# The second attention's weighings issued two at a time, with four buffers of probabilities in place of six

**Profiler page.** One profiled execution on the slowest core, in us unless ns is written; L12 is line 12 of the kernel. 1 busy time (PEld: TensorE's weight loads), 2 busy tenths in 40 slices (PEclk: granted clock), 3 DMA queues, 4 the chain that ended last, 5 costly groups with the idle time before them and its releaser, 6 DMA issues.

```text
span 1260.3 us, 30832 instructions
## 1 busy us (share of the span) xinstructions
PE 1074.0 (85%) x9234; PEld 772.4 (61%) x9234; DVE 865.5 (69%) x2318; ACT 529.4 (42%) x953; POOL 515.5 (41%) x875
## 2 busy tenths in 40 slices
PE   2599999999999698989886489999999999766665
PEld 2477777777777556566654246666666666434443
DVE  2846665556656467676656488888888888388886
ACT  1332222222222211111113336666666666578886
POOL 0324444444444222221210224454555554566664
PEclk7699999999999899999898869999999999779898
DMA  9423333333332000000002797777878776630000
GB/s 214 127 71 88 90 91 91 91 91 91 91 89 81 18 1 0 0 0 0 1 1 50 155 159 149 157 160 159 156 163 161 159 157 139 206 118 25 25 25 29
DMA packets 121313, 116.06 MB, mean 92 GB/s; under 512 B 45075, under 2 KB 114230, under 8 KB 121270
## 3 DMA queue, kind: packets, MB, share of 16 engines
q1 hardware_dynamic: 121270, 115.55, 39.1%
HBM read 79.15 MB, written 36.00 MB: 91 GB/s over the span
## 4 chain that ended last, share of the span: by engine, by line
PE 48%; DVE 20%; issue 11%; ACT 9%; SPq 6%; DMA 3%; POOL 2%; DVEq 2%; POOLq 0%; ACTq 0%
PE bank L1495 25%; DVE nm L1281 7%; PE bank L1653 6%; PE bank L1589 3%; ACT v_all L1006 3%; ACT v_all L999 2%; ACT v_all L993 2%; DVE hT L1200 2%; PE bank L1765 2%; PE bank L1578 2%; DVE yn L1189 2%; PE bank L1735 1%; PE bank L1751 1%; POOL rs L706 1%; PE bank L1828 1%
## 5 line engine op out<-in xcount | busy, mean ns | idle before, releaser
L1281 DVE TENSOR_REDUCE nm<-bank 112x1 f32<-112x375 f32 x512 | 247.3, 537 | 14.9 <-PE bank L1735 14.2
L954 ACT ACTIVATE pT<-bank 125x448 f32<-125x448 f32 x384 | 185.0, 543 | 54.6 <-PE bank L1751 53.8
L1735 PE MATMUL bank<-ks,qs 96*128 96x375 bf16 x512 | 166.8, 338 | 24.2 <-DMA qs<-q_parts_dram 19.4
L1751 PE MATMUL bank<-qs,ks 128*128 128x112 bf16 x1536 | 138.0, 213 | 0.6 <-DMA qs<-mrow 0.6
L1751 PEld LDWEIGHTS bank<-qs,ks 128*128 128x128 bf16 x1536 | 112.2, 99 | 21.7 <-issue 1.0
L1765 PE MATMUL bank<-pT,vaug 125*32 125x112 f32 x3072 | 100.1, 263 | 0.0
L905 ACT ACTIVATE yT<-bank,bcol,gcol 128x448 f32<-128x448 f32 x48 | 32.2, 721 | 159.9 <-PE bank L1635 159.9
L1653 PE MATMUL bank<-wffT,hT 128*112 128x256 f32 x384 | 99.1, 391 | 0.0
L1495 PE MATMUL bank<-wv1T,ctxT 128*125 128x256 f32 x384 | 88.0, 379 | 0.0
L1495 PE MATMUL bank<-ctxT,wk1T 128*128 128x375 f32 x256 | 86.0, 478 | 0.0
L1765 PEld LDWEIGHTS bank<-pT,vaug 125*32 125x32 f32 x3072 | 69.2, 109 | 24.0 <-issue 15.9
(11 more groups left out here) (204 smaller groups left out, 2288.7 us busy)
## 6 DMA issues: line engine op xcount, KB each, us to landing
k_parts_dram<-kp SPq DMA_DIRECT2D x192, 93.8 KB, 3.5
ks<-k_parts_dram SPq DMA_DIRECT2D x64, 281.2 KB, 4.2
cnat<-in_ctx_dram SPq DMA_DIRECT2D x32, 375.0 KB
ks<-k_parts_dram SPq DMA_DIRECT2D x64, 187.5 KB, 3.9
ks<-k_parts_dram SPq DMA_DIRECT2D x64, 93.8 KB, 3.4
q_parts_dram<-qp SPq DMA_DIRECT2D x48, 112.0 KB, 2.2
qs<-q_parts_dram SPq DMA_DIRECT2D x64, 84.0 KB, 4.0
x_stream<-in_x_dram SPq DMA_DIRECT2D x4, 896.0 KB, 14.9
```

What stands on the lines that cost most here:

```text
L954: act.activation(pT[:, u % 6, :], B3[u % 3][0:TP], ACT.Exp).then_inc(probs_made, 1)
L1281: dve.tensor_reduce(nm[:, h:h + 1], A3[h % 3][0:L], AX_X, ALU.max, negate=True).then_inc(head_max_taken, 1)
L1735: mm(A3[h % 3], qs[par][0:KS, h * L:h * L + P], ks[par][0:KS, h * T:(h + 1) * T], start=True, stop=True).then_inc(max_scores_made, 1)
L1751: last = mm(B3[c][:, j * L:(j + 1) * L], ks[par][:, h * T + c * TP:h * T + c * TP + P], qs[par][:, h * L:(h + 1) * L], start=True, stop=True)
```

**Starting point.**

- time, median of 3 runs: 1264.13 us (1262.24 to 1269.51)
- profiled execution: time, span: 1262.24 us, 1260.3 us
- TensorE busy, matmuls: 1074.0 us (85%)
- VectorE busy: 865.5 us (69%)
- ScalarE busy: 529.4 us (42%)
- GpSimd busy: 515.5 us (41%)
- mean granted TensorE clock: 0.941
- DMA moved: 116.06 MB, 92 GB/s

**Reference program.**

```python
# x: [32, 112, 256], ctx_1024: [32, 375, 256], float32
x = x + L0_xattn(layernorm(x), ctx)      # softmax over 375 rows, one head of 256
x = x + L0_ffn(layernorm(x), ...)        # 3 blocks of two linears, layernorm and gelu between
x = x + L1_xattn(ctx, layernorm(x), ...) # the part that the change touches
x = x + L1_ffn(layernorm(x), ...)        # rounded activations, ternary weights

def _L1_xattn_ref(x, latents, w_q, w_kv, w_out, b_out):   # x = ctx, latents = normed rows
    q = latents @ w_q.T
    k, v = jnp.split(x @ w_kv.T, 2, axis=-1)
    ...                                                    # 16 heads of 16
    attn = jnp.einsum('blhd,bshd->bhls', q, k) * SCALE
    attn = jax.nn.softmax(attn, axis=-1)
    out = jnp.einsum('bhls,bshd->blhd', attn, v)
    out = out.reshape(B, L, DIM)
    return out @ w_out.T + b_out
```

**Change tried.**

`pT` has four buffers in place of six, and an exponential waits for the weighing four units back, in place of six. TensorE's `step3` calls `weigh` for two units after the scores of units 4, 6, 8, 10, 12 and 14 (units 12 to 14 have no scores), in place of three units after those of 5, 8, 11 and 14.

```diff
--- before.py
+++ after.py
@@ -174,7 +174,7 @@
         vaug = [b3(f"vaug{i}", [TP, TC, H * VW + VPAD]) for i in range(3)]
         qs = [b3(f"qs{i}", [P, H * L + P - L], BF16) for i in range(3)]
         ks = [b3(f"ks{i}", [P, H * T + 8], BF16) for i in range(3)]
-        pT = b3("pT", [TP, 6, 4 * L])
+        pT = b3("pT", [TP, 4, 4 * L])
         n1_bc = b3("n1_bc", [P, D])
         s3.close()
 
@@ -949,9 +949,9 @@
 
             def exps(b, u):
                 act.wait_ge(shifted_scores_made, 12 * b + u + 1)
-                if not isinstance(b, int) or 12 * b + u >= 6:
-                    act.wait_ge(values_weighed, 12 * b + u - 5)
-                act.activation(pT[:, u % 6, :], B3[u % 3][0:TP], ACT.Exp).then_inc(probs_made, 1)
+                if not isinstance(b, int) or 12 * b + u >= 4:
+                    act.wait_ge(values_weighed, 12 * b + u - 3)
+                act.activation(pT[:, u % 4, :], B3[u % 3][0:TP], ACT.Exp).then_inc(probs_made, 1)
 
             def pv_out(b):
                 act.wait_ge(values_weighed, 12 * b + 12)
@@ -1763,7 +1763,7 @@
                 for j in range(4):
                     h = 4 * g + j
                     last = mm(PV3[32 * j:32 * j + 32, g, :], vaug[par][:, c, h * VW:h * VW + 32],
-                              pT[:, u % 6, j * L:(j + 1) * L], start=(c == 0), stop=(c == TC - 1),
+                              pT[:, u % 4, j * L:(j + 1) * L], start=(c == 0), stop=(c == TC - 1),
                               tile_position=(0, 32 * j))
                 last.then_inc(values_weighed, 1)
 
@@ -1802,9 +1802,9 @@
                         if heads:
                             scores_for_max(*heads.pop(0))
                         u = TC * g + c
-                        if u >= 5 and c == TC - 1:
-                            for ready in range(u - 5, u - 2):
-                                weigh(b, par, ready // TC, ready % TC)
+                        if u >= 4 and u % 2 == 0:
+                            weigh(b, par, (u - 4) // TC, (u - 4) % TC)
+                            weigh(b, par, (u - 3) // TC, (u - 3) % TC)
                         if later and (g, c) == (0, 1):
                             fin_rows(b - 1)
                         if later and (g, c) == (1, 0):
```

**Estimate beforehand.** The prediction took VectorE's wait for TensorE's projection as the time to win: 0.14 to 0.24 us in each of 31 batches, 4.3 to 7.4 us, some 6 us in all. It forecast 1258 us, between 1251 and 1266.

**Outcome.** New time over old: 1.0077, so slower.

The changed kernel is slower: its median over 11 runs is 1275.85 us (1268.74 to 1278.72), that of the kernel before, over 11 runs beside it, 1267.40 us (1262.24 to 1269.51). The ratio is 1.0077, with a 95% interval of 1.0057 to 1.0097. The profiled executions took 1277.96 us after and 1262.24 us before, so the two traces lie further apart (15.7 us) than the medians (8.4 us): the traced execution of the kernel before is its fastest.

The account below looks back on a forecast made before the run.

Parts of the forecast that it names:

- the chain to the projection: Second attention: VectorE's normed rows, transposes, scores, weighings, projection; one weighing fewer (0.24 us), netting 0.14 to 0.24 us a batch.
- 6 us in all: Gain forecast from the shorter path to TensorE's projection: 0.14 to 0.24 us in each of 31 batches, 4.3 to 7.4 us.
- VectorE's idle time ahead of its addition: VectorE's wait for TensorE's projection before adding projected rows to x: 35.4 us, 1.26 us in each of 28 batches.
- two more switches may eat a part: TensorE, 93% busy, enters weighings two more times a batch, which may eat part of the gain; no size given.
- the 0.10 us: Gap ahead of the weighings: a change of kind (bf16 matmuls before the float32 projection) costs up to 0.1 us.
- The strongest way to the other side: Maxima's copy behind a delayed exponential on ScalarE: transfer 0.3 us later, TensorE waits for it; 0.4 us each gives 1273 us.
- too small a chance: The prediction gave the changed kernel a chance of 0.11 of being slower, against 0.46 faster by over 0.5%.
- ScalarE's longer waits do no harm: Exponentials wait for the weighing four units back, 0.5 us later in places; TensorE asks three units on, ScalarE busy 190.60/310.00 us.

**Why the prediction was wrong.**

**The main cause.** The kernel became 8.4 us slower (1275.85 against 1267.40 us) because a ring of waits that decides when the next batch can start got longer. The changed order put two blocks of weighings (runs of them with nothing between), in place of one, into a ring that the prediction had not measured, and the four buffers delayed a copy in it. The ring runs: first maximum scores of a batch whose queries have just landed, turning (transpose) of the next batch's maxima on TensorE, copy on ScalarE, transfer of the copy and six loads behind it on SyncE's queue, landing of the queries, first maximum scores again. Added up in one batch of the changed kernel's trace it is 2.57 us (scores to copy) + 5.18 us (copy to the issue of the sixth load) + 3.34 us (landing) + 0.12 us = 11.2 us, and the period measured is 11.28 us, where it was 10.92 us. Two runs show that this is the cause. With the pairs and four buffers kept but the turning and the copy moved forward, the kernel took 1266.99 us, the 1266.91 us of the kernel before. With the kernel before left as it was but the copy one exponential later, it took 1276.41 us, the changed kernel's 1275.85 us. Each half of the change costs a part: the order alone measured 1.0052 of the time before, the buffers alone 1.0021, both 1.0077. That the halves add up is chance and no evidence, since the buffers delay the copy by 0.39 us with the triples and by 0.16 us with the pairs. The period follows the ring in all four kernels that lengthen it, less some 0.2 to 0.3 us that it had to spare (the period is the mean between 27 turnings of one trace, 10.92 us before; the copy's delay is a mean of 27, and the order's 0.43 us is the same in nearly every batch):

| kernel | ring longer by | period | longer by | spare |
|---|---|---|---|---|
| triples, four buffers | 0.39 us (copy) | 11.10 us | 0.18 us | 0.21 us |
| pairs, six buffers | 0.43 us (order) | 11.14 us | 0.22 us | 0.21 us |
| the change: pairs, four buffers | 0.43 + 0.16 us | 11.28 us | 0.36 us | 0.23 us |
| kernel before, copy one exponential later | 0.64 us (copy) | 11.28 us | 0.36 us | 0.28 us |

These periods are those of single traces, and the one of the kernel before is of its fastest execution (1262.24 us). By the medians of all executions, over 31 batches, the same four kernels take 0.05, 0.15, 0.27 and 0.31 us a batch longer, which leaves 0.28 to 0.34 us to spare. The hundredths are not to be relied on. The spare time can also be seen directly: in the kernel before the first maximum scores began 0.35 us behind the landing of their queries in the mean, where a matmul that has to wait begins 0.12 us behind it, and right behind it (within 0.15 us) in 6 of 26 batches; in the changed kernel in 21 of 27.

**That the chain to the projection gets shorter, by 0.14 to 0.24 us a batch: right.** From the transposes to VectorE's addition it took 2.77 us in place of 3.04 us, so 0.27 us less. Of this 0.18 us lie ahead of the projection, as forecast; 0.09 us are the projection itself, which is quicker when it does not follow weighings.

**That this is worth its time, 6 us in all: wrong, and this step failed.** The prediction took VectorE's idle time ahead of its addition, 35.4 us, for time to be won, since nothing else of VectorE waited. But other paths were within a few tenths of a microsecond of the same period. The ring had 0.2 to 0.3 us to spare, and TensorE about 0.4 us (below). And SyncE's queue needs 10.7 us or more a batch for its fifteen transfers. With the turning and the copy moved forward in the kernel before, and the projection ahead of all three weighings, the chain was 0.9 us shorter; yet the kernel took 1263.45 us, ratio 0.9971, SyncE waited nowhere from 820 to 1040 us, and its loop took 10.88 us in the mean. That the queue is the limit there is read from this trace; no run eased the queue. With the chain 0.27 us shorter and the ring out of the way, the pairs took 1266.99 us, so of the 6 us nothing was left, TensorE's additional work (below) included. The idle time ahead of one operation says what that operation waits for, not what comes free when the wait goes. SyncE's queue can be read in the timeline of the kernel before: between the transfers of the maxima's rows at 910.89 and 921.97 us it issues fourteen others almost without a gap, and from 820 to 1040 us it waited for the copy only 1.0 us in all.

**That two more switches may eat a part: right in kind, priced too low.** A triple took 0.71 us from its start to the next instruction (909.56 to 910.27 us) and a pair 0.52 us (907.59 to 908.11 us). So one weighing takes 0.19 us and leaving a block 0.14 us; entering one costs 0.10 us more than going on (0.26 us from the start of the matmul ahead, in place of 0.16 us). A block costs 0.24 us beside its weighings, of which the prediction had seen the 0.10 us. The changed kernel's trace has, around its projection (L1495) and around a pair (L1765):

```profile
904.36 0.33 PE L1735 MATMUL bank<-ks,qs 96*128 96x375 bf16 x1
904.52 1.03 PE L1495 MATMUL bank<-woT,pvs 128*112 128x256 f32 x4
905.39 0.36 PE L1751 MATMUL bank<-qs,ks 128*128 128x112 bf16 x4
...
907.34 0.32 PE L1735 MATMUL bank<-ks,qs 96*128 96x375 bf16 x1
907.59 0.59 PE L1765 MATMUL bank<-pT,vaug 125*32 125x112 f32 x16
908.11 0.25 PE L1740 MATMUL bank<-identb,npart 112*96 112x112 bf16 x1
```

Two blocks more are 2 x 0.24 = 0.48 us. The projection takes 0.87 us to the next matmul (904.52 to 905.39 us), where right behind weighings it took 0.96 us (907.43 to 908.39 us). Together TensorE has some 0.4 us more to do in a batch. That is about what it had lost before the change to waiting for VectorE's reductions: the delays of its maximum scores, each start against the usual 0.05 or 0.16 us behind the instruction ahead, add up to 0.4 us a batch. The waits of the kernel before (780 to 1090 us) are these; a weight load and its matmul wait at the same moments, so their two rows do not add:

```profile
PEld bank L1735 <- DVE nm L1281: 15.9, 49, 0.6
...
PE bank L1735 <- DVE nm L1281: 3.7, 18, 0.2
...
PEld bank L1735 <- DMA qs<-q_parts_dram: 1.1, 1, 1.1
PE bank L1735 <- DMA qs<-q_parts_dram: 0.9, 1, 0.9
```

So the spare time is used up. The waits of the changed kernel show it, with VectorE now waiting for TensorE and TensorE for the loads:

```profile
ACT pT L954 <- PE bank L1765: 72.8, 110, 2.4
...
PEld bank L1765 <- issue: 27.7, 127, 0.3
DVE nm L1281 <- PE bank L1735: 22.4, 55, 0.4
...
PE bank L1735 <- DMA qs<-q_parts_dram: 4.8, 13, 1.0
```

With the ring out of the way (turning and copy moved forward), TensorE's weight loads wait 4.6 us in all for VectorE's reductions, and the pairs are no faster than the kernel before. The weighings run on a quarter of the array's columns, the scores on all of it; the Trainium skill, in "TensorEngine Tiling (Array Packing)", Key Properties, says that changing the tiling mode drains TensorE. The 0.2 us that a weight load waits at such a change, with "issue" as the reason (27.7 us in 127 cases), agrees. The weighings are also float32 where the scores are bf16, but the price does not go with the type. The projection is float32 on all columns, and it starts 0.16 us behind a bf16 score (904.36 to 904.52 us), as another bf16 score does. And a triple took 0.71 us to the next instruction whether that was the float32 projection (906.72 to 907.43 us) or a bf16 matmul (909.56 to 910.27 us).

**The strongest way to the other side: the right place and about the right price, but the wrong thing waited for, and too small a chance.** The prediction saw that the copy stands behind a delayed exponential and priced the slow case at 1273 us. The copy did come later, by 0.16 us and not 0.3 us. But TensorE waits for the maxima's rows no more than before (0.7 us once, where it was 0.8 us once). What comes late are the loads that SyncE issues behind their transfer: TensorE's matmuls wait for queries in 13 cases, 4.8 us in all, where they did once, for 0.9 us. And the larger delay, 0.43 us, is on TensorE itself, ahead of the turning: there the prediction counted weighings only on the chain to the projection, and not on the other paths through the same list.

**That ScalarE's longer waits do no harm, since results are asked for three units on: right for the scores, wrong for the copy.** ScalarE waited 72.8 us for weighings, in 110 cases, and TensorE's own waits for exponentials stayed small (10.3 us, where they were 6.7 us, and 0.5 us with the pairs and six buffers). The harm came through the one other operation that stands among the exponentials.

**What to carry to other kernels.**

When work is reordered on one engine, count it anew between every pair of events that other engines hang on, not only on the chain that the change is meant to shorten; here a block moved off one path had gone onto another with 0.2 to 0.3 us to spare. Follow a load from its landing back through the queue that issues it: a queue that issues in order ties a copy to all loads behind it, and its total per turn of the loop (here at least 10.7 of 10.9 us) is a floor that no row of busy time shows. Before an idle time is counted as gain, find the next longest ring, since that one and not the idle time caps it.

**What the runs showed of the hardware.**

Where SyncE's queue is full (the projection issued first), its issues of these transfers last 0.34 to 0.85 us in the batch from 897.68 to 908.38 us and start 0.44 to 1.23 us apart, so fifteen of them fill a loop of 10.7 us, while the DMA engines are 78% busy. The Trainium skill, in "DMA: Bandwidth & Descriptors", Issuing engines are not separate DMA queues, says that issuing from further engines saves only the issuing sequencer's time, which is usually small beside the transfer. One issue is indeed small here (0.57 us, median, beside 3.7 us from its start to the landing), but their sum was what ended last when the projection went first. Whether issuing some of them elsewhere would help was not tried.

Entering matmuls on 32 of the array's columns cost TensorE 0.10 us more than going on, and leaving them 0.14 us, at a granted clock of 1.00; going from bf16 to float32 on all columns cost nothing more than the usual 0.16 us between starts.
